# Modulation rows and norms moved between slots, products without use in two waits, last tile cut at 512

**Trace summary.** How to read it: one execution, slowest core, us unless ns; L and a number is a source line. 1 busy time by engine, 2 the same in 40 slices (tenths; PEclk the granted TensorE clock), 3 DMA queues, 4 the chain that set the end, 5 groups by cost and what they waited for, 6 DMA issues and landing times.

```text
span 184.5 us, 3428 instructions; the slowest of 8 cores (182.1 to 184.5 us)
## 1 busy us (share of the span) xinstructions
PE 166.5 (90%) x1173; PEld 127.5 (69%) x1173; DVE 139.2 (75%) x351; ACT 101.2 (55%) x208; POOL 110.3 (60%) x161
## 2 busy tenths in 40 slices
PE   7889979579999999999999979957999999999684
PEld 7783635334677854678777768845988888889563
DVE  1917899793496892585968998599999998786940
ACT  3225979969748967482957545352443533343310
POOL 5502466399048998024592998789788775344430
PEclk9999999999999999999999999996999999999889
DMA  5899991000000000000000000000000000100000
GB/s 130 202 293 264 326 298 44 2 0 0 0 2 4 0 4 0 0 4 2 0 5 0 4 0 0 0 4 0 2 28 5 28 28 0 32 0 28 28 28 28
DMA packets 6692, 8.41 MB, mean 46 GB/s; under 512 B 530, under 2 KB 5522, under 8 KB 6676
## 3 DMA queue, kind: packets, MB, share of 16 engines
q1 hardware_dynamic: 6528, 8.19, 14.8%
q10 hardware_dynamic: 148, 0.01, 0.1%
HBM read 7.16 MB, written 1.05 MB: 44 GB/s over the span
## 4 chain that ended last, share of the span: by engine, by line
PE 55%; DVE 25%; issue 6%; DMA 4%; POOL 4%; ACT 3%; SPq 0%; POOLq 0%; DVEq 0%
PE banks L1054 8%; PE banks L888 8%; PE banks L1072 6%; DMA wmod_sb<-wmod 4%; PE banks L915 4%; PE banks L897 4%; PE banks L979 4%; PE banks L935 3%; PE banks L967 3%; DVE f_hmax L1376 2%; DVE f_h L1369 2%; PE banks L850 2%; PE banks L948 2%; PE banks L944 2%; DVE f_hs L1352 2%
## 5 line engine op out<-in xcount | busy, mean ns | idle before, releaser
L1054 PE MATMUL banks<-guH,f_xqTH 128*128 128x512 f32 (+1 forms) x48 | 19.3, 402 | 0.0
L1054 PE MATMUL banks<-guL,f_xqTH 128*128 128x512 f32 (+1 forms) x48 | 18.5, 386 | 0.0
L1054 PE MATMUL banks<-guH,f_xqTL 128*128 128x512 f32 (+1 forms) x48 | 18.4, 382 | 0.0
L1072 PE MATMUL banks<-wdH,hqTH 128*128 128x256 f32 (+1 forms) x48 | 15.7, 326 | 2.4 <-DVE hqTL L1322 2.4
L850 PE MATMUL banks<-wqkv,hT 128*128 128x512 f32 x32 | 15.6, 609 | 0.8 <-ACT hT L613 0.7
L888 PE MATMUL banks<-hT,wqkv 128*128 128x512 f32 x32 | 14.9, 602 | 1.3 <-ACT cb_row L566 0.9
L474 POOL TENSOR_TENSOR f_ha<-f_ha,f_hnsc 128x704 f32<-128x704 f32 (+2 forms) x10 | 11.4, 1148 | 7.3 <-DVE f_ha L1359 7.0
L487 POOL TENSOR_TENSOR f_hv<-f_h,f_hr 128x704 f32<-128x704 f32 (+2 forms) x10 | 11.5, 1153 | 6.1 <-DVE f_hr L1382 6.1
L1239 DVE SCALAR_TENSOR_TENSOR phiT<-banks,bqk,ex 128x512 f32<-128x512 f32 x8 | 6.0, 751 | 11.8 <-ACT ex L648 11.8
L445 POOL TENSOR_SCALAR_AFFINE_SELECT sT<-sT 128x1024 f32<-128x1024 f32 x8 | 8.7, 1092 | 9.2 <-ACT sT L685 9.2
L1072 PE MATMUL banks<-wdL,hqTH 128*128 128x256 f32 (+1 forms) x48 | 14.2, 295 | 0.0
(11 more groups left out here) (180 smaller groups left out, 508.2 us busy)
## 6 DMA issues: line engine op xcount, KB each, us to landing
X<-x_own SPq DMA_DIRECT2D x2, 512.0 KB, 13.1
wmod_sb<-wmod SPq DMA_DIRECT2D x1, 1024.0 KB, 12.8
out<-X SPq DMA_DIRECT2D x8, 128.0 KB, 1.8
raw_d<-w_down SPq DMA_DIRECT2D x1, 704.0 KB, 10.3
raw_gu<-w_gate SPq DMA_DIRECT2D x1, 640.0 KB, 10.7
raw_gu<-w_up SPq DMA_DIRECT2D x1, 640.0 KB, 10.8
phiT<-x_first SPq DMA_DIRECT2D x2, 256.0 KB, 3.1
wmod_sb<-wmod SPq DMA_DIRECT2D x1, 512.0 KB, 8.0
```

The lines of the kernel that those rows point to most:

```text
L1054: last = nc.tensor.matmul(banks[:, 3 * p + piece, 0:w], x[:, p, kc, :], g[:, kc, lo:lo + w], start=(n == 0), stop=(n == len(products) - 1))
L1072: last = nc.tensor.matmul(y_ps, a[0:rows, p, f, :], w[0:rows, f, :], start=(n == 0), stop=(n == len(products) - 1))
```

**Starting point.**

- median of 3 runs: 185.23 us (185.18 to 185.64)
- profiled execution: 186.21 us
- its span, slowest core: 184.5 us (cores 182.1 to 184.5)
- TensorE busy: 166.5 us, 90%
- VectorE busy: 139.2 us, 75%
- ScalarE busy: 101.2 us, 55%
- GpSimd busy: 110.3 us, 60%
- chain that ended last: PE 55%, DVE 25%, issue 6%, DMA 4%, POOL 4%, ACT 3%

**Task.**

```python
mod = (silu(c) @ wmod).reshape(4, 6, 1, 256)
sa, ca, ga, sb, cb, gb = (mod[:, i] for i in range(6))
ga, gb = guarded(ga), guarded(gb)          # sign(g) * max(|g|, 0.25)
h = layernorm(x) * (1 + ca) + sa           # x: 4 x 2048 x 256
# causal linear attention, 16 heads of 16, phi(u) = elu(u) + 1
q, k, v = phi(h @ Wq.T + bq), phi(h @ Wk.T + bk), h @ Wv.T + bv
numer = einsum(q, cumsum(k v^T)); denom = einsum(q, cumsum(k))
x = x + ga * ((numer / (denom + 1e-6)) @ Wo.T + bo)
h = layernorm(x) * (1 + cb) + sb
# every factor of the three products below goes through blockwise FP4
# (blocks of 16: scale = max|.|/6, round to the grid, scale back); inner width 704
x = x + gb * fp4_linear(silu(fp4_linear(h, w_gate)) * fp4_linear(h, w_up), w_down)
```

**Change tried.** The copies of the modulation rows follow the attention part of slots 4 and 5, where their products are issued, instead of preceding that of slots 5 and 6, and two of the three rows now go in the second product. The norms of the fourth group are made in slot 7 instead of 6. TensorE gets nine products of 512 columns before the transposes of the first tile, and five before the output product of the tile before the last; nothing reads them. The last tile is cut at 512 instead of 384 columns, with one more wait for ScalarE and one for both pieces on VectorE.

```diff
-STATS_IN, NORM_IN = {0: 2, 3: 3}, {0: 1, 3: 2, 6: 3}
+STATS_IN, NORM_IN = {0: 2, 3: 3}, {0: 1, 3: 2, 7: 3}
-WARM_UP, KEEP_WARM = 20, {"mod": 2, "xT": 3}
+WARM_UP, KEEP_WARM, SEAM_WARM, TAIL_WARM = 20, {"mod": 2, "xT": 3}, 9, 5
...
         def pieces(T):
-            return ((0, FA * P), (FA * P, FF)) if T in (0, OWN - 1) else ((0, FF),)
+            at = {0: FA * P, OWN - 1: (FA + 1) * P}.get(T)
+            return ((0, at), (at, FF)) if at else ((0, FF),)
...
                 if n == 0:
-                    nc.scalar.activation(ga_row[:], b[:, 0:D], ACT.Copy)
-                    nc.scalar.activation(sb_row[:], b[:, D:2 * D], ACT.Copy).then_inc(W["rows_ready"], 1)
+                    nc.scalar.activation(ga_row[:], b[:, 0:D], ACT.Copy).then_inc(W["rows_ready"], 1)
                 else:
-                    nc.scalar.activation(cb_row[:], b[:, 0:D], ACT.Copy, bias=1.0).then_inc(W["rows_ready"], 1)
+                    nc.scalar.activation(sb_row[:], b[:, 0:D], ACT.Copy)
+                    nc.scalar.activation(cb_row[:], b[:, D:2 * D], ACT.Copy, bias=1.0).then_inc(W["rows_ready"], 1)
...
                     for n, (lo, hi) in enumerate(pieces(T - 1)):
                         act.wait_ge(F["hv"], made(T - 1, n))
+                        if T == OWN:
+                            act.wait_ge(F["h"], made(T - 1))
...
-                if s in (5, 6):
-                    rows(s - 5)
                 if s >= 0:
                     attention(s)
+                if s in (4, 5):
+                    rows(s - 4)
...
-                    lo, w = ((2 * D, 2 * D), (4 * D, D))[n]
+                    lo, w = ((2 * D, D), (3 * D, 2 * D))[n]
...
                 if there(1) and T != 0:
                     turn_x(T + 1)
+                if T == OWN:
+                    keep_busy(0, TAIL_WARM)
...
                     if T == 1:
+                        take(6, None)
+                        keep_busy(6, SEAM_WARM)
                         pe.wait_ge(F["pad"], 1)
...
-                    if T == 1:
-                        take(6, None)
...
+            def keep_busy(bank, n):
+                for _ in range(n):
+                    nc.tensor.matmul(banks[:, bank, :], guH[:, 0, 0:P], guH[:, 0, 0:512], start=True, stop=True)
...
-                        dve.wait_ge(F["ha"], made(T - 1, n))
+                        dve.wait_ge(F["ha"], made(T - 1, n) if T < OWN else made(T - 1))
```

**Effect.** Slower: a run takes 0.88% more time than it did.

The change made the kernel slower by 0.9%: its comparable executions took 187.01 and 187.21 us, against 185.12 to 185.64 for the kernel before, a ratio of 1.0088 (95% interval 1.0052 to 1.0125). In some executions (two of these four, and all of the two experiments given without a time) two or four cores of a die were held at a lower clock for most of the span; these executions are left out, and of the two experiments only cores and stretches that were not so held are read. The forecast was 183.4.

A forecast was written before the change was run, and what follows sets the result against it. TensorE was taken as the path from slot 6 to about 103 us, VectorE as the limit to about 149, then tail products and GpSimd's scaling. Gains 0.86 + 0.1 + 0.9, about 1.8 from 185.2, gave 183.4 us, range 182.3 to 184.7.

The forecast's parts named there:

- The slot 6 wait: Slot 6, TensorE: q0 starts 0.86 us late behind ScalarE's row copies; copying them in slot 5 gains 0.86 us, mostly lasting.
- The norms moved free of charge: Fourth group's norms, 2.10 us of ScalarE, move to slot 7, where ScalarE otherwise waits on TensorE; should cost nothing.
- The seam: Near 124 us: nine unused products fill TensorE idle time, but VectorE is the limit to about 149 us; 0.1 us at most.
- The tail: Tile before the last: 18 products take 2.62 instead of 4.08 us; last tile's transposes start about 0.9 us earlier.
- I had the cut come out even: Last tile: waiting for both pieces costs VectorE about 0.2 us, but the smaller second piece gives as much back.
- The 0.2 us that I gave to the wait for both pieces: Last tile, VectorE: waiting for both pieces was to cost about 0.2 us.
- The five products by themselves: Ahead of the 18 products of the tile before the last: they bring the short form, ending near 176.2 us.
- The strongest way to no gain: Clock falls before the last output product, giving 1.46 us back; slot 6 gain also lost: 185.8 us. No separate chance given.
- My sum: Whole kernel: 0.86 + 0.1 + 0.9, less a little lost, about 1.8 us from 185.2.

The follow-up runs named there:

- the two experiments given without a time: The kernel before with only modulation rows and norms moved; the changed kernel with the last tile cut at 384 again, without the two added waits. Neither has a comparable time.

**Why the prediction was wrong.**

The forecast was 183.4 us, faster by 1.8; the kernel took 187.0 and 187.2 against 185.2, and 0.4% more than the kernel before in a repeat, there not clear of no change. The three places of the change are called front (modulation rows and norms; from the second modulated group in slot 5 to the first gate product), seam (nine products without use) and tail (five products without use and the cut at 512; from the transposes of the fourth feed-forward tile to the end).

The main cause is the last tile's cut at 512 columns with its added waits: it keeps the loss up whatever the front does. With the cut and the old front the kernel took 1.0043 times the kernel before (0.9992 to 1.0095). With the cut, and with a repeated product that fills TensorE's wait in slot 5, it took 1.0047 times (1.0001 to 1.0093). With the same filling and the cut back at 384 columns it took 0.9933 times (0.9893 to 0.9974). The last two differ in nothing but the cut and its waits, but were measured on two chips, each against the kernel before on its own.

The cut costs in two ways. It lengthens the tail from 33.3 to 34.15 us on every core whose clock stays up. And it leaves TensorE 2.1 us with only six transposes ahead of the last output product (177.70 to 179.81 on core 0), where it had 1.65 us before (176.03 to 177.68 on core 1). Behind the 2.1 us the clock fell to half of full speed (1.2 GHz) on 6 of the 30 cores read with the cut at 512, three of them in the repeat of the changed kernel. On these six the last 18 products took 4.0 to 4.1 us instead of 2.60, and the tail 35.6 to 35.7. Behind 1.65 us it fell on none of the 14 cores read with the cut at 384 and the five products without use kept.

Step by step:

- The slot 6 wait. I forecast that q0, the first query product, would start 0.86 us earlier, and that most of this would last. On cores whose clock stays up it did, even a little more: the front takes 76.2 instead of 77.3 us, 1.1 less. The norms moved free of charge, as forecast.
- What I left out there: the move also takes away a wait of 1.68 us ahead of TensorE's transposes of x, and so lengthens the quiet stretch behind the second modulation product from 2.04 to 2.58 us. On four of eight cores the clock fell behind it, four products took 3.10 instead of 1.98 us, and the front 77.9 us: the gain of 1.1 became a loss of 0.6. In all profiles the fall came on 16 of 32 cores with the rows moved and the stretch left as it is, on none of 16 with the rows where they were, and on none of 16 with the stretch filled by the repeated product, where the front took 76.2 us on all. The forecast counted waits on the path, not what idle time off the path does to the clock. Alone, though, this repair did not lower the time (1.0047).
- The seam. I said that next to nothing would come of it, as VectorE is the limit there. Right: the clock rose from 0.72 to 1.00, and the stretch from the first gate product to the fourth tile's transposes is 36.5 us on every core of both profiles, with the clock fallen or not, with the products or without.
- The tail, the step that failed. I took the slowest core's tail, where 18 products took 4.08 us, for the tail of the kernel, and forecast that the last tile's transposes would start 0.9 us earlier. That tail was the tail of three cores of eight, 34.8 us; the other five already had the short form, and 33.3 us. On the three the change gives 0.65 us, on the five it takes 0.8. The size was off as well. I had the cut come out even, but the transposes wait for the first piece. With 512 columns in place of 384 it takes 0.14 us more on each of two VectorE steps and 0.23 more on GpSimd (1.07 for 0.84), and VectorE comes to it 0.36 us later, as a short step of 0.18 us took 0.54 beside GpSimd's longer one. The 0.2 us that I gave to the wait for both pieces do not show. The five products by themselves were right: the fall near 173 us, on three of eight cores before, came on none of the 44 cores read that had them, and the tail took 33.3 us when the cut stayed at 384.
- The strongest way to no gain, a clock fall ahead of the last output product, was the true one in part: it came in the repeat, for 1.5 us, as I had priced it. (Its terms add up to 185.7 us, not 185.8.) I gave it too little weight; and it needs only one core in eight, since the slowest sets the time. In the first profile of the changed kernel it did not come at all, and there the slowest core was slow by a late start and the fall in slot 5.
- The slowest core. 184.5 us before was 35.9 + 77.3 + 36.5 + 34.8; 185.0 after was 36.5 + 77.9 + 36.5 + 34.1. My sum took the falls of one core away and never asked what the others would show. The best core went from 182.1 to 181.2 us, and none of that reaches the time.

The Trainium skill, in TensorE: Matmul & The Clock Gate, section "What's actually happening", describes a clock with two levels that follows how busy the engine has been. The traces agree for the falls told above: each is to 0.5 of full speed. Cores held low for most of a span show another value, 0.81. The same page, in "Why this matters for your kernels", asks for no long idle gaps between bursts of matmuls. Here the longest gap in the stretch of slot 5 is 1.05 us and the clock still fell, on half of the cores; short transposes between waits did not hold it up.

What stays open: the time with the cut at 384 and slot 5 not filled, so how much the fall in slot 5 costs by itself once the tail is sound. With slot 5 filled, the cut back at 384 took 2.9 us off the median (187.7 to 184.8, on two chips), of which the tail read here accounts for 2.3 at most (35.6 to 33.3). Open is also how much of the difference between 0.9% and 0.4% is the chip and how much the small number of executions: the kernel before took 185.12 to 185.64 us in the four executions that gave the 0.9%, and 185.3 to 188.0 in the 38 taken beside the experiments.

**What to carry to other kernels.**

When the time is that of the slowest of several cores, read every core of the profile before summing: a wait or a clock fall that one core shows may be absent on most, and a repair of it that costs the others something loses. When a wait is taken off TensorE, look where it will wait instead: here two short waits (1.05 and 0.45 us) with six small transposes around them let the clock fall, and one of 1.68 us elsewhere did not. Products without use belong in such stretches. Each repair is worth timing only when the other ways to a late core are closed too: here one repair alone left the time as it was, and two together made the kernel 0.7% faster than it had been before the change.

**What the runs showed that was not expected.**

- Which cores fall differs between profiles of the same kernel: near 38 us cores 0, 2, 5 and 6 in one and 0, 1, 4 and 5 in the other; ahead of the last output product none, then three of eight. The instruction order is the same, and front, middle and tail take only the values given above, to within about 0.1 us.
- The largest difference between cores arises ahead of the second modulated group, and it adds to whatever comes later on the same core. It goes with a clock fall near 12 us, where the change touches nothing. In the eight profiles, 27 of 64 cores had the clock fall there once (at 10.8 to 12.5 us); they modulated their second group at 35.8 to 37.0 us. Two had a low clock twice as long, from 11 to 18 us, and came to it at 38.8 and 38.9; one fell at 23.4 and came at 37.9. The other 34 came at 34.1 to 35.9.
- The kernel before ranged from 185.26 to 188.03 us over 22 comparable executions on one of the two chips of the experiments; four executions within 0.5 us, as at first, are no measure of that spread.
